# Expanding keys and values of one head at a time, K and V blocks alternating, in an 8-core attention and FFN layer

**Profile.** One profiled execution on the slowest core, in us unless ns is written; L12 is line 12 of the kernel. 1 busy time (PEld: TensorE's weight loads), 2 busy tenths in 40 slices (PEclk: granted clock), 3 DMA queues, 4 the chain that ended last, 5 costly groups with the idle time before them and its releaser, 6 DMA issues.

```text
span 5034.8 us, 50723 instructions; the slowest of 8 cores (5016.3 to 5034.8 us)
## 1 busy us (share of the span) xinstructions
PE 3029.8 (60%) x18190; PEld 1412.5 (28%) x18190; DVE 1019.1 (20%) x1924; ACT 1218.3 (24%) x1280; POOL 359.8 (7%) x469
## 2 busy tenths in 40 slices
PE   3762824445666666666666666666667888844660
PEld 1220301112333333333333333333333333311210
DVE  0110100001222222222222222222221000044116
ACT  0000001112344334433443344334432000000110
POOL 4421022230000000000000000000001000000000
PEclk9875967776788778877887788778879999976775
DMA  9748030001000000000000000000004343320003
GB/s 137 105 67 129 0 67 0 0 7 35 1 1 1 1 1 1 1 1 1 1 1 1 1 1 1 1 1 1 1 1 81 76 88 77 86 40 8 0 0 133
DMA packets 76767, 145.48 MB, mean 29 GB/s; under 512 B 12338, under 2 KB 53428, under 8 KB 70516
## 3 DMA queue, kind: packets, MB, share of 16 engines
q0 software_dynamic: 68080, 116.29, 14.3%
q1 hardware_dynamic: 8452, 25.95, 1.4%
HBM read 233.31 MB, written 16.78 MB: 50 GB/s over the span
## 4 chain that ended last, share of the span: by engine, by line
PEldq 35%; DVE 16%; issue 15%; PEld 13%; ACT 7%; DMA 4%; DVEq 2%; ACTq 2%; POOL 2%; POOLq 1%; another core or an unknown queue 1%; SPq 0%
PEldq L269 35%; DVE AR L269 16%; ACT AR L269 7%; PEld mix L269 4%; PEld psE L269 3%; DVEq L269 2%; ACTq L269 2%; POOL AR L269 2%; POOLq L269 1%; PEld psL L269 1%; PEld sB L269 1%; DMA AR<-wqbT 1%; PEld ptP L269 1%; DMA AR<-xoT 1%
## 5 line engine op out<-in xcount | busy, mean ns | idle before, releaser
L269 PE MATMUL sB<-AR 128*128 128x512 bf16 (+1 forms) x1152 | 474.6, 505 | 249.5 <-DVEq L269 221.0
L269 PE MATMUL mix<-AR 128*128 128x129 bf16 x5120 | 424.2, 228 | 262.1 <-DVEq L269 172.7
L269 PE MATMUL sA<-AR 128*128 128x256 bf16 (+1 forms) x1664 | 417.7, 388 | 217.9 <-ACTq L269 152.8
L269 ACT ACTIVATE AR<-sA,consts 128x1024 bf16<-128x1024 f32 x320 | 356.6, 1114 | 569.5 <-PEq L269 549.6
L269 PE MATMUL psE<-AR 128*128 128x512 bf16 x2048 | 480.0, 398 | 16.5 <-issue 10.2
L269 PEld LDWEIGHTS mix<-AR 128*128 128x128 bf16 x5120 | 323.3, 101 | 589.0 <-DVEq L269 392.9
L269 PE MATMUL ptP<-idn,AR 128*128 128x128 bf16 x5120 | 416.6, 228 | 37.0 <-ACTq L269 36.5
L269 ACT ACTIVATE AR<-sB,consts 128x1024 bf16<-128x1024 f32 x320 | 356.6, 1114 | 168.1 <-PEq L269 141.0
L269 ACT COPY AR<-ptP 128x1024 bf16<-128x1024 bf16 x192 | 194.4, 1012 | 657.3 <-PEq L269 657.3
L269 PEld LDWEIGHTS ptP<-idn,AR 128*128 128x128 bf16 x5120 | 336.9, 102 | 47.8 <-ACTq L269 47.6
L269 ACT ACTIVATE AR<-AR 128x1024 bf16<-128x1024 bf16 (+3 forms) x76 | 76.5, 1006 | 1043.2 <-DVEq L269 1043.2
(11 more groups left out here) (92 smaller groups left out, 1816.1 us busy)
## 6 DMA issues: line engine op xcount, KB each, us to landing
AR<-xT POOLq DMA_DIRECT2D x256, 128.0 KB, 10.7
AR<-wo_sta POOLq DMA_DIRECT2D x32, 1024.0 KB, 10.1
AR<-xoT SPq DMA_DIRECT2D x32, 512.0 KB, 9.7
AR<-xoT POOLq DMA_DIRECT2D x32, 256.0 KB, 22.5
AR<-wqaT POOLq DMA_DIRECT2D x4, 2048.0 KB, 68.7
AR<-wqbT POOLq DMA_DIRECT2D x8, 1024.0 KB, 30.8
out<-AR SPq DMA_DIRECT2D x16, 512.0 KB, 2.7
out<-AR POOLq DMA_DIRECT2D x16, 512.0 KB, 2.9
```

The source lines that it names most:

```text
L269: ins = getattr(h, meth)(*args, **kw)
```

**Timings so far.**

| what | before |
|---|---|
| median time of 2 runs | 5043.99 us (5041.57 to 5046.42) |
| profiled execution, time and span | 5036.5 us, 5034.8 us |
| TensorE busy (share of the span) | 3029.8 us (60%) |
| ScalarE busy | 1218.3 us (24%) |
| VectorE busy | 1019.1 us (20%) |
| GpSimd busy | 359.8 us (7%) |
| mean granted TensorE clock, this core | 0.799 of full speed |

**Computes.**

```python
ckv, k_pe = (ckv_kpe[..., :KVR], ckv_kpe[..., KVR:])        # KVR = 256
kv = _rmsnorm(ckv, kv_a_ln_w) @ wkv_b.T                     # 32 heads x 192
kv = kv.reshape(B, S, H, NOPE + VD)
k_nope, v = (kv[..., :NOPE], kv[..., NOPE:])                # 64 and 128 a head
...
scores = jnp.einsum('bqhd,bkhd->bhqk', q_full, k_full) * softmax_scale
scores = jnp.where(causal[None, None], scores, jnp.finfo(scores.dtype).min)
attn = jax.nn.softmax(scores, axis=-1)
out = jnp.einsum('bhqk,bkhd->bqhd', attn, v).reshape(B, S, H * VD)
return out @ wo.T
```

**Patch.** The weights of K and V come as one tensor, 192 columns a head, in one SBUF tile. K and V have two buffers each, chosen by the head's parity. The expansion runs at every head, for that head alone, in one score tile: K blocks in its first 512 columns and V blocks (128 columns a matmul) in its second 512, in turn. The rest of the diff is unused views and debug code, which is left out of the build.

```diff
-        def emit_expansion(h, bank_v, bank_k, gate):
-            war = [tok_flash_done.get(h - 3), tok_flash_done.get(h - 2)]
-            hp2 = [h % 3, (h + 1) % 3]
+        def emit_expansion(h, bank):
+            hp = h % 2
+            war = tok_flash_done.get(h - 2)
             ev = []
+            kn_ev = [None] * 8
+            v_ev = [None] * 8
             em.waits("pe", [t_wkvb])
-            v_ev = [None] * 8
             for b in range(8):
+                if b >= 1:
+                    em.wait("pe", kn_ev[b - 1])
+                for c in range(2):
+                    em.opw("pe", [t_wkvb], "matmul", bank[0:64, 0:512],
+                           wkvb_sb[c][:, h * 192: h * 192 + 64],
+                           cnorm[c][:, b * 512:(b + 1) * 512],
+                           start=(c == 0), stop=(c == 1))
+                t_kn = em.mark("pe")
+                em.waits("dve", [t_kn, war, t_init, t_init_p])
+                em.op("dve", "tensor_copy", Kf[hp][0:64, b * 512:(b + 1) * 512],
+                      bank[0:64, 0:512])
+                kn_ev[b] = em.mark("dve")
+                ev.append(kn_ev[b])
                 if b >= 1:
                     em.wait("pe", v_ev[b - 1])
                 for sub in range(4):
                     kk = b * 4 + sub
                     for c in range(2):
                         em.opw("pe", [t_wkvb], "matmul",
-                               bank_v[:, sub * 256:(sub + 1) * 256],
+                               bank[:, 512 + sub * 128: 512 + sub * 128 + 128],
                                cnorm[c][:, kk * 128:(kk + 1) * 128],
-                               Vw_sb[c][:, h * 128:(h + 2) * 128],
+                               wkvb_sb[c][:, h * 192 + 64: h * 192 + 192],
                                start=(c == 0), stop=(c == 1))
                 t_v = em.mark("pe")
-                em.waits("act", [t_v, war[0], war[1], t_init, t_init_p])
-                b3 = bank_v[:].rearrange("p (s w) -> p s w", w=256)
-                for i in range(2):
-                    dst = Vx[hp2[i]][:, b * 4 * VSTRIDE:(b + 1) * 4 * VSTRIDE]
-                    dst = dst.rearrange("p (s w) -> p s w", w=VSTRIDE)[:, :, 0:128]
-                    em.op("act", "copy", dst, b3[:, :, i * 128:(i + 1) * 128])
+                em.waits("act", [t_v, war, t_init, t_init_p])
+                dst = Vx[hp][:, b * 4 * VSTRIDE:(b + 1) * 4 * VSTRIDE]
+                dst = dst.rearrange("p (s w) -> p s w", w=VSTRIDE)[:, :, 0:128]
+                em.op("act", "copy", dst,
+                      bank[:, 512:1024].rearrange("p (s w) -> p s w", w=128))
                 v_ev[b] = em.mark("act")
                 ev.append(v_ev[b])
-            em.waits("pe", [gate])
-            for i in range(2):
-                prev = None
-                for b in range(8):
-                    if prev is not None:
-                        em.wait("pe", prev)
-                    for c in range(2):
-                        em.opw("pe", [t_wkvb], "matmul",
-                               bank_k[0:64, i * 512:(i + 1) * 512],
-                               Kn_sb[c][:, (h + i) * 64:(h + i) * 64 + 64],
-                               cnorm[c][:, b * 512:(b + 1) * 512],
-                               start=(c == 0), stop=(c == 1))
-                    t_kn = em.mark("pe")
-                    em.waits("dve", [t_kn, war[i], t_init, t_init_p])
-                    em.op("dve", "tensor_copy",
-                          Kf[hp2[i]][0:64, b * 512:(b + 1) * 512],
-                          bank_k[0:64, i * 512:(i + 1) * 512])
-                    prev = em.mark("dve")
-                    ev.append(prev)
             tok_exp_ready[h] = ev
-            tok_exp_ready[h + 1] = ev
...
-                if cur is not None and nxt["h"] != cur["h"] and nxt["h"] % 2 == 0:
+                if cur is not None and nxt["h"] != cur["h"]:
                     if r - 1 >= 0:
                         em.wait("pe", tok_exp[r - 1])
-                    emit_expansion(nxt["h"], scores[(r + 1) % 2],
-                                   scores[r % 2], tok_exp[r])
+                    emit_expansion(nxt["h"], scores[(r + 1) % 2])
                 emit_qk(r + 1)
```

More of the change, by code:

```diff
@@ L103, in prepare_inputs @@
     wqbT = C(wq_b_p.reshape(H * QHD, 1024).T)
-    wkvb3 = wkv_b.T.reshape(256, 32, 192)
-    knT = C(np.ascontiguousarray(wkvb3[:, :, 0:64]).reshape(256, 2048))
-    vwT = C(np.ascontiguousarray(wkvb3[:, :, 64:192]).reshape(256, 4096))
+    wkvbT = C(wkv_b.T)
     wo_sta = C(np.transpose(wo.reshape(32, 128, 32, 128), (0, 3, 2, 1)))
@@ L134, in prepare_inputs @@
     shared = dict(
-        wkvaT=wkvaT, wqaT=wqaT, wqbT=wqbT, knT=knT, vwT=vwT, wo_sta=wo_sta,
+        wkvaT=wkvaT, wqaT=wqaT, wqbT=wqbT, wkvbT=wkvbT, wo_sta=wo_sta,
         A_sta=A_sta, B_sta=B_sta, WqT=WqT, keysT=keysT,
@@ L312, in build @@
     din("wqbT", (1024, 4096), F32)
-    din("knT", (256, 2048), F32)
-    din("vwT", (256, 4096), F32)
+    din("wkvbT", (256, 6144), F32)
     din("wo_sta", (32, 128, 32, 128), F32)
@@ L676, in _emit @@
             return
[L678 to L683, removed]
+    wkvb_sb = [ar.v(112 * KB + c * 12 * KB, 12 * KB) for c in range(2)]
+    Kf = [ar.v(136 * KB + i * 8 * KB, 8 * KB) for i in range(2)]
+    Vx = [ar.v(152 * KB + i * 8448, 8448) for i in range(2)]
     P_sb = [ar.v(169 * KB + i * 2 * KB, 2 * KB) for i in range(2)]
     PT_sb = [ar.v(173 * KB + i * 2 * KB, 2 * KB) for i in range(2)]
+    accT = [ar.v(177 * KB + i * 4224, 4224, F32) for i in range(2)]
+    m_run = ar.v(186 * KB, 32, F32)
+    mnb = [ar.v(186 * KB + 64 + 32 * i, 16) for i in range(2)]
+    mx_c = ar.v(186 * KB + 128, 4, F32)
+    f_c = [ar.v(186 * KB + 136 + 4 * i, 4, F32) for i in range(2)]
+    diff8 = ar.v(186 * KB + 160, 32, F32)
+    mrow = [ar.v(186 * KB + 256 + 256 * i, 256, BF16, (0, 1)) for i in range(2)]
     att_tm = ar.v(187 * KB, 256)
     rcp_c = ar.v(187 * KB + 256, 4, F32)
+    dbg_it_sb = ar.v(188 * KB, 16 * KB, F32)
     t_wo01 = None
@@ L703, in _emit @@
         for c in range(2):
-            em.dma("pool", "gwkvb", Kn_sb[c][:], d["knT"][c * 128:(c + 1) * 128, :])
-            t_wkvb = em.dma("pool", "gwkvb", Vw_sb[c][:], d["vwT"][c * 128:(c + 1) * 128, :])
-        for i in range(3):
+            t_wkvb = em.dma("pool", "gwkvb", wkvb_sb[c][:], d["wkvbT"][c * 128:(c + 1) * 128, :])
+        for i in range(2):
             em.op("dve", "memset",
@@ L788, in emit_qk @@
             par = it % 2
-            hp = cu["h"] % 3
+            hp = cu["h"] % 2
             if it - 2 >= 0:
@@ L799, in emit_qk @@
             tok_qk[it] = em.mark("pe")
-        emit_expansion(0, scores[0], scores[1], None)
+        emit_expansion(0, scores[0])
         emit_qk(0)
@@ L832, in _emit @@
                 em.waits("pe", [fin_act_prev[0]])
-                hpp = prev["h"] % 3
+                hpp = prev["h"] % 2
                 kbp = prev["kb"]
@@ L892, in _emit @@
             em.dma("sp", "gdbg", d["dbg_attn"], Q)
+            for i in range(2):
+                em.dma("sp", "gdbg", d["dbg_kf"][i * 128:(i + 1) * 128, :], Kf[i][:])
+                em.dma("sp", "gdbg", d["dbg_vx"][i * 128:(i + 1) * 128, :], Vx[i][:])
+                em.dma("sp", "gdbg", d["dbg_acc"][i * 128:(i + 1) * 128, :], accT[i][:])
+                em.dma("sp", "gdbg", d["dbg_P"][i * 128:(i + 1) * 128, :], P_sb[i][:])
+            em.dma("sp", "gdbg", d["dbg_mr"], m_run)
+            em.dma("sp", "gdbg", d["dbg_it"][:, 0:4096], dbg_it_sb[:, 0:4096])
         if upto == "D":
@@ L1270, in _emit @@
                                 d["out"][ofc * 128:(ofc + 1) * 128, :], out_sb[p][:])
-        for p, q in ((0, "sp"), (1, "sp")):
-            em.op(q, "wait_ge", em.sem_dma[f"gout{p}"], 16 * em.ndma[f"gout{p}"])
+        for p in range(2):
+            em.op("sp", "wait_ge", em.sem_dma[f"gout{p}"], 16 * em.ndma[f"gout{p}"])
         if "gdbg" in em.sem_dma:
```

**Effect.** Run time went down by 9.0%.

| what | before | after |
|---|---|---|
| median time | 5043.53 us (10 runs) | 4599.17 us (4574.51 to 4737.95, 11 runs) |
| ratio, 95% interval | 1 | 0.9096 (0.9082 to 0.9111) |
| profiled execution, time and span | 5036.5 us, 5034.8 us | 4591.93 us, 4590.3 us |
| ScalarE, VectorE busy | 1218.3, 1019.1 us | 1229.8, 1019.8 us |

In some executions one die ran disturbed; ratios leave these out, medians do not. By the ratio the time after is 0.9096 x 5043.5 = 4588 us, 456 us less.

What follows compares the result with a forecast made beforehand. The prediction saw the expansions bound by a ping-pong of TensorE and evacuation waits, not by an engine's work. Expansions falling from 869 to 442 us, with 30 us given back for interruptions, made 4645 us, range 4570 to 4800.

Steps and rivals of the forecast that it cites:

- keep the high clock: In the expansions, TensorE mostly busy holds its high clock: 0.60 us for two 512-column matmuls, 0.62 us for eight of 129.
- the low clock 2.2 us: Expansion at the low clock: a block is 1.03 + 1.05 + gaps, 2.2 us; 595 us in all, 245 us saved net.
- saves no work: In the split expansion, V matmuls keep their columns in twice as many instructions, so no work is saved.
- 442 us for 32 heads: Expansions: a block about 1.6 us, a head 8 x 1.6 plus some 1 us, 13.8 us; 427 us less than 869.
- 16 more interruptions of the loop: Flash loop: sixteen added interruptions, estimated at 2 us each, give 30 us back.
- The way to the other side: Score tile halves in the expansion don't overlap: 3.86 us a block, 1020 us for 32 heads, about 5225 us; slower: 0.03.

**Why the prediction was right, and where its sum was off.**

The prediction was 4645 us, 4570 to 4800; the time is 4588 us by the ratio of 0.9096, 4599 us as a median.

**The main cause: alternating the K and V blocks.** In the kernel before, TensorE stood still behind every block until it was evacuated: 1.35 us behind 1.86 us of V matmuls, 0.98 us behind 1.03 us of K matmuls. With the blocks in turn it waits 0.23 us behind each, and a block of both kinds takes 1.66 us. With the alternation alone undone, the kernel took 5200 us instead of 4588; with the alternation alone put into the kernel before, two heads at a time as ever, it took 4508 us instead of 5044. So the alternation carries more than the whole gain.

**It pays twice, through covered waits and through the clock, in about equal parts.** The prediction held that TensorE, mostly busy now, would keep the high clock that it has in the loop, and it did: on the slowest core the granted clock was 1.00 in 31 of its 32 expansions, where the K blocks had been at 0.50 before. How much of the gain that is shows in the changed kernel with the alternation undone, when its waits are filled with matmuls that nothing reads: 5200 us became 4882 (318 us for the clock), and the alternation then gave 294 us more, to 4588. Filling the waits of the kernel before saved 214 us in the same way (4829 us). The two parts can't be added in any order: how the alternated form would run at the low clock throughout was not tried; on the slowest core its first expansion alone, which began at the low clock behind a 22 us pause of TensorE and stayed there, took 21.0 us against 14.4 us for most later ones. A block took 2.50 us there, where the prediction gave the low clock 2.2 us. By that one expansion, 32 at the low clock would take 672 us, 205 us more than measured; this is an estimate.

**The split into single heads is a cost, not a gain.** The prediction said that it saves no work; the runs give it a price of about 80 us against the alternation by pairs, in a kernel that also kept the three buffers and both score tiles. A triple of one V block for two heads and two K blocks takes 2.91 us, two pairs of single blocks 3.32 us: the eight V matmuls of 256 columns take 1.03 us against 2 x 0.61 us for 128 columns, and one gap of 0.23 us falls away. That is 52 us over 16 pairs; the wait at the end of the expansion, which the split has twice for two heads, is another 17 us.

**The terms of the sum that were mis-sized.** The expansions were put at 442 us for 32 heads, 13.8 us each, and took 467.1 us. The sum let a K block and its evacuation set the pace of a block (0.60 + 0.98, about 1.6 us); in the trace the V matmuls and a gap of 0.23 us on either side outlast that evacuation, and a block takes 1.66 us. Some 7 us more are the first expansion at the low clock. The other error was larger and of the other sign: 16 more interruptions of the loop were put at 2 us each, 30 us lost. In fact the loop took 110.2 us for two heads instead of 113.3, so that 49 us were won. The loop now starts at the high clock: behind an expansion the first eight matmuls with V took 0.64 us, where they took 1.05 us before. The sum had no term for that. That it is the clock shows where, with the alternation undone, the waits alone were filled: the loop went from 57.9 to 54.8 us a head. The added interruption shows no cost: with the blocks alternated and half as many interruptions, the loop took 109.8 us for two heads, within what cores of one run differ by (another core of the changed kernel has 108.8). The two errors, 25 us one way and about 80 us the other, cancel in part, which is luck: with the expansions sized rightly the forecast would have been some 80 us too high instead of 57.

**The way to the other side did not come.** It was that the two halves of the one score tile might not overlap, with 3.86 us a block. In the trace VectorE reads the K half while TensorE writes the V half, from 1997.83 to 1998.41, and neither is longer for it: the copy takes 0.68 us as it did before, the V matmuls 0.61 us as they do with the alternation undone and the waits filled.

**What to carry to other kernels.**

Where TensorE fills a tile and then waits for its evacuation, look for a second, independent chain of such blocks and issue the two in turn, each in a PSUM bank of its own and evacuated by an engine of its own, as here; then keep the widest blocks, for splitting the work by heads gave part of the gain back. Price the waits with the clock: here they cost about as much through the low clock of the matmuls between them as through standing still. Filling a wait with matmuls that nothing reads is a cheap test of that share, and in this kernel was itself worth 4%.

**What was not expected.**

In the expansion of the kernel before whose rows are shown, no wait behind a block was longer than 1.41 us, and TensorE was busy for 53% of the K blocks; still the granted clock stayed at 0.50 in these. At 69% in the changed kernel it stayed at 1.00.

But the share of busy time does not settle it. Window of the changed kernel's first expansion on its slowest core, behind a pause of TensorE of 22 us (from and to, length, then busy us of TensorE, its weight loads, VectorE, ScalarE and GpSimd, the granted clock, DMA share and GB/s):

```profile
1153.55:1174.40 20.85, 16.36 (x80) 7.74 (x82) 5.46 (x8) 4.68 (x8) 1.06 (x2) 0.50 0.53 102
```

and of the first expansion in the kernel that alternates by pairs of heads:

```profile
1146.20:1172.80 26.60, 20.34 (x96) 8.65 (x96) 10.93 (x16) 8.59 (x16) 1.07 (x2) 0.88 0.46 80
```

TensorE was busy for 78% and 76%. The second came up to a mean of 0.88, the first stayed at 0.50 for all its 20.9 us. On six more cores of that execution the first expansion took as long (20.6 to 20.7 us), but on core 0, behind a pause of 23 us, the same blocks did raise the clock:

```profile
1159.87 1.03 PE L267 MATMUL sA<-AR 128*64 128x512 bf16 x2 [0.23 <-issue]
1161.13 0.61 PE L267 MATMUL sA<-AR 128*128 128x128 bf16 x8 [0.23 <-issue]
```

There it went from 0.50 to 1.00 at the end of the first of these rows, and the expansion took 17.1 us. So the one-head blocks keep a high clock that the loop hands them, and raised a low one within the first expansion on one core of eight; the cause was not tried. On the slowest core it was the loop that raised the clock, and the later expansions began at 1.00.

The changed kernel has a gap of 0.23 us between most groups of matmuls in an expansion: 2 x 0.23 of every 1.66 us, 28% of its blocks. Before a V block, and before K blocks too in the kernel that alternates by pairs, the profile names no engine that TensorE waited for; before a K block of the changed kernel it names VectorE, with the same 0.23 us. Which instruction takes it was not tried.
